# The second weight's quantization by partition scalars and DMA transposes, in an eight-core int8 feed-forward kernel

**Profiler page.** How to read it: one execution, slowest core, us unless ns; L and a number is a source line. 1 busy time by engine, 2 the same in 40 slices (tenths; PEclk the granted TensorE clock), 3 DMA queues, 4 the chain that set the end, 5 groups by cost and what they waited for, 6 DMA issues and landing times.

```text
span 276.9 us, 2952 instructions; the slowest of 8 cores (271.3 to 276.9 us)
## 1 busy us (share of the span) xinstructions
PE 255.1 (92%) x1132; PEld 184.9 (67%) x1138; DVE 185.5 (67%) x216; ACT 96.2 (35%) x123; POOL 21.5 (8%) x29
## 2 busy tenths in 40 slices
PE   1999999999998896996999958999999999999994
PEld 0788886688886685775887837888888554444441
DVE  1574629495974985967949769899938834444443
ACT  3553531147362261570541734521544510000000
POOL 0320003001101103011011011001000000000000
PEclk9999999999999999799899996999999999999999
DMA  6999954636296294493492771974108922222222
GB/s 156 311 308 315 312 191 119 207 92 228 77 272 185 76 296 159 121 323 127 174 307 89 244 212 76 311 219 116 38 2 252 352 81 78 76 76 76 78 76 76
DMA packets 17518, 47.64 MB, mean 172 GB/s; under 512 B 2080, under 2 KB 2080, under 8 KB 14944
## 3 DMA queue, kind: packets, MB, share of 16 engines
q1 hardware_dynamic: 17424, 47.19, 53.7%
q0 software_dynamic: 80, 0.26, 0.4%
HBM read 43.25 MB, written 4.19 MB: 171 GB/s over the span
## 4 chain that ended last, share of the span: by engine, by line
PE 57%; DVE 23%; DMA 18%; issue 0%; ACT 0%; SPq 0%; ACTq 0%
PE bank L561 20%; DMA w_raw<-w 16%; PE bank L478 10%; PE bank L479 10%; PE bank L480 10%; DVE w_ints L391 9%; DVE w_part L377 5%; DVE w_split L356 4%; DVE w_inverse L385 3%; PE bank L517 3%; DMA x_raw<-x_turned 2%; PE bank L547 1%; DVE w_scale L383 1%; PE bank L487 1%; PE bank L490 1%; PE bank L493 1%
## 5 line engine op out<-in xcount | busy, mean ns | idle before, releaser
L478 PE MATMUL bank<-w_split,x_split 128*128 128x512 f32 x252 | 101.1, 401 | 9.1 <-DVE w_split L356 8.9
L479 PE MATMUL bank<-w_split,x_split 128*128 128x512 f32 x252 | 99.8, 396 | 0.0
L480 PE MATMUL bank<-w_split,x_split 128*128 128x512 f32 x252 | 99.7, 395 | 0.0
L286 ACT ACTIVATE w_split<-w_raw 128x512 fp32r<-128x512 f32 x68 | 42.5, 629 | 79.0 <-PE bank L480 55.3
L478 PEld LDWEIGHTS bank<-w_split,x_split 128*128 128x128 f32 x252 | 48.5, 192 | 22.6 <-DVE w_split L356 11.8
L356 DVE TENSOR_TENSOR w_split<-w_raw,w_split 128x512 fp32r<-128x512 f32 x64 | 43.1, 674 | 26.2 <-ACT w_split L286 26.1
L561 PE MATMUL bank<-w_ints,y_turned 128*128 128x512 bf16 x250 | 55.1, 379 | 0.3
L480 PEld LDWEIGHTS bank<-w_split,x_split 128*128 128x128 f32 x252 | 48.4, 192 | 10.4
L479 PEld LDWEIGHTS bank<-w_split,x_split 128*128 128x128 f32 x252 | 48.6, 193 | 10.0
L377 DVE TENSOR_REDUCE w_part<-w_raw 128x128 f32<-128x2048 f32 x16 | 36.5, 2284 | 24.8 <-DMA w_raw<-w 24.8
L561 PEld LDWEIGHTS bank<-w_ints,y_turned 128*128 128x128 bf16 x256 | 24.9, 98 | 29.5
(11 more groups left out here) (42 smaller groups left out, 75.2 us busy)
## 6 DMA issues: line engine op xcount, KB each, us to landing
w_raw<-w SPq DMA_DIRECT2D x68, 256.0 KB, 5.1
w_raw<-w SPq DMA_DIRECT2D x16, 1024.0 KB, 7.1
x_raw<-x_turned SPq DMA_DIRECT2D x16, 256.0 KB, 8.6
x_again<-x SPq DMA_DIRECT2D x4, 1024.0 KB, 8.0
out<-result SPq DMA_DIRECT2D x16, 256.0 KB, 2.4
labels<-label SPq DMA_DIRECT2D x1, 0.5 KB, 5.5
a_raw<-lora_a,a_row POOLq DMA_INDIRECT x1, 8.3
```

The source lines that it names most:

```text
L286: copy(w_split[:, i % SPLIT, 0, :], w_raw[:, i % RAW, :], ACT.Copy).then_inc(w_high_ready, 1)
L478: mm(bank[:, :], x_split[:, t, 0, c, :], w_split[:, s, 0, :], start=c == 0, stop=False)
L479: mm(bank[:, :], x_split[:, t, 0, c, :], w_split[:, s, 1, :], start=False, stop=False)
L480: return mm(bank[:, :], x_split[:, t, 1, c, :], w_split[:, s, 0, :], start=False, stop=False)
```

**Timings so far.**

| what | value |
|---|---|
| time, median of 3 runs | 295.09 us (292.43 to 296.04) |
| span of the profiled execution, slowest core | 276.9 us (cores: 271.3 to 276.9) |
| TensorE (PE) busy | 255.1 us, 92% |
| VectorE (DVE) busy | 185.5 us, 67% |
| ScalarE (ACT) busy | 96.2 us, 35% |
| GpSimd (POOL) busy | 21.5 us, 8% |
| DMA | 47.64 MB, 53.7% of 16 engines' span, mean 172 GB/s |

**Computes.**

```python
# x: (8, 512, 2048) f32, one label per sample; weight, ffn weight: (2048, 2048) f32
y = einsum('bsd,od->bso', x, weight)
low = einsum('bsd,bdr->bsr', x, lora_A[label])           # rank 32
y = y + einsum('bsr,or->bso', low, lora_B_w) * 0.5

def quantize(x):                                          # per row
    amax = clip(max(abs(x), axis=-1, keepdims=True), 1e-8, None)
    scale = amax / 127
    return clip(round(x / scale), -128, 127).astype(int8), scale

w_int8, w_scale = quantize(ffn_weight)
y_int8, y_scale = quantize(y)
out = x + matmul(y_int8, w_int8.T) * y_scale * w_scale.T
```

**Change tried.** Each block of the second weight is loaded with an output column to a partition instead of an inner index to a partition. The column's scale is then one scalar of its partition, found by one reduction on VectorE; GpSimd has no part in it. The multiplication takes the inverse from that scalar and writes int16 into a buffer of its own; ScalarE makes bf16 of it in place; and a DMA transpose issued on SyncE's queue writes the block, turned, to where the matmuls read it. The scales of all columns go to a row in device memory and come back spread over all partitions. The table of pieces gives each pair of blocks 5 parts of the stream. The diff, with declarations of semaphores and a loop for pieces behind the stream left out:

```diff
@@ -42,14 +43,14 @@
     NQ = D // BANK
     PER_Q = BANK // P
     NB = D // P
-    PAIRS = C // 2
 
     x = nc.dram_tensor("x", [T, D], F32, kind="ExternalInput").ap()
     x_turned = nc.dram_tensor("x_turned", [C, P, T], F32, kind="ExternalInput").ap()
     label = nc.dram_tensor("label", [P, 1], I32, kind="ExternalInput").ap()
     w = nc.dram_tensor("w", [NQ * (C + 1), P, BANK], F32, kind="ExternalInput").ap()
     lora_a = nc.dram_tensor("lora_a", [L * P, C * R], F32, kind="ExternalInput").ap()
-    w2 = nc.dram_tensor("w2", [NB, P, PAIRS * P * 2], F32, kind="ExternalInput").ap()
+    w2 = nc.dram_tensor("w2", [NB, P, D], F32, kind="ExternalInput").ap()
+    w2_scale_row = nc.dram_tensor("w2_scale_row", [NB, P], F32, kind="Internal").ap()
     out = nc.dram_tensor("out", [T, D], F32, kind="ExternalOutput").ap()
 
 
@@ -67,26 +68,17 @@
     DOWN_AT = 12
 
 
-    pieces = [("top", 0), ("top", 1)]
+    y_tops_from = 3 * PARTS + SPLIT + 1
+    piece_at = {y_tops_from + t: ("y_top", t) for t in range(NT)}
     for j in range(0, NB, 2):
-        pieces += [("scale", j), ("mult", j), ("scale", j + 1), ("mult", j + 1)]
-        if j + 2 < NB:
-            pieces += [("top", j + 2), ("top", j + 3)]
-    y_tops_from = 3 * PARTS + SPLIT + 1
-    piece_at = {}
-    at = A_AT + 1
-    for piece in pieces:
-        while y_tops_from <= at < y_tops_from + NT:
-            piece_at[at] = ("y_top", at - y_tops_from)
-            at += 1
-        piece_at[at] = piece
-        at += 1
-    scaled_at = {piece[1]: i for i, piece in piece_at.items() if piece[0] == "mult"}
+        at = A_AT + 1 + j // 2 * 5
+        piece_at.update({at: ("top", j), at + 1: ("mult", j), at + 2: ("top", j + 1), at + 3: ("mult", j + 1)})
+    mult_at = {piece[1]: i for i, piece in piece_at.items() if piece[0] == "mult"}
 
     out_units = [(q, t) for t in range(NT) for q in range(2)] + [(q, t) for q in range(2, NQ) for t in range(NT)]
 
     with ExitStack() as ctx:
-        base = [16512]
+        base = [SCRATCH + 128]
 
         def sb(name, shape, dt, size):
             tensor = nc.alloc_sbuf_tensor_at(name, shape, dt, offset=base[0])
@@ -106,14 +98,15 @@
         quarter_bytes = C * BANK * 2
         w2_at = base[0]
         w2_ints = sb("w2_ints", [P, NQ, C, BANK], BF16, NQ * quarter_bytes)
-        w2_raw = sb("w2_raw", [P, 2, PAIRS, P, 2], F32, 2 * C * P * 4)
+        w2_raw = sb("w2_raw", [P, 2, D], F32, 2 * D * 4)
+        w2_whole = sb("w2_whole", [P, 2, D], I16, 2 * D * 2)
         w2_scale = sb("w2_scale", [P, D], F32, D * 4)
         ring_at = base[0]
         w_split = sb("w_split", [P, SPLIT, 2, BANK], F32R, SPLIT * 2 * BANK * 4)
         w_raw = sb("w_raw", [P, RAW, BANK], F32, RAW * BANK * 4)
         low_stack = sb("low_stack", [P, T], F32R, T * 4)
-        w2_part = sb("w2_part", [P, 2, P], F32, 1024)
-        w2_inverse = sb("w2_inverse", [P, P], F32, 512)
+        w2_own = sb("w2_own", [P, NB], F32, 64)
+        w2_inverse = sb("w2_inverse", [P, NB], F32, 64)
         ident_half = sb("ident_half", [P, P], BF16, 256)
         labels = sb("labels", [P, 1], I32, 32)
         a_row = sb("a_row", [P, 1], I32, 32)
@@ -210,8 +205,13 @@
             def load_w2(j):
                 if j >= 2:
                     sp.wait_ge(w2_scaled, j - 1)
-                sp.dma_start(w2_raw[:, j % 2, :, :, :].rearrange("p g n i -> p (g n i)"), w2[j]
-                             ).then_inc(w2_loaded[j % 2], DMA)
+                sp.dma_start(w2_raw[:, j % 2, :], w2[j]).then_inc(w2_loaded[j % 2], DMA)
+
+            def turn_w2(j):
+                q, m = divmod(j, PER_Q)
+                sp.wait_ge(w2_rounded, j + 1)
+                sp.dma_start_transpose(w2_ints[:, q, :, m * P:(m + 1) * P], w2_whole[:, j % 2, :].bitcast(BF16)
+                                       ).then_inc(w2_turned[j % 2], DMA)
 
             load_w(0)
             load_x(0)
@@ -231,6 +231,14 @@
                     load_w(i + RAW)
                 if piece_at.get(i, ("", 0))[0] == "mult" and piece_at[i][1] + 2 < NB:
                     load_w2(piece_at[i][1] + 2)
+                if piece_at.get(i - 3, ("", 0))[0] == "mult":
+                    turn_w2(piece_at[i - 3][1])
+                if i == y_tops_from + NT:
+                    sp.wait_ge(w2_own_ready, NB)
+                    sp.dma_start(w2_scale_row.rearrange("j p -> p j"), w2_own[:, :], allow_slow_non_contiguous=True).then_inc(w2_row_stored, DMA)
+                    sp.wait_ge(w2_row_stored, DMA)
+                    sp.dma_start(w2_scale[:, :], w2_scale_row.rearrange("j p -> (j p)").unsqueeze(0).to_broadcast([P, D])
+                                 ).then_inc(w2_scale_loaded, DMA)
             for t in range(NT):
                 sp.wait_ge(y_done, 3 * NT + t + 1)
                 sp.dma_start(x_again[t][:, :], x[t * P:(t + 1) * P, :]).then_inc(x_again_loaded[t], DMA)
@@ -265,10 +273,6 @@
             step.settle()
             nc.gpsimd.indirect_dma_start(out=a_raw[:, :, :].rearrange("p c r -> p (c r)"), out_offset=None, in_=lora_a,
                                          in_offset=bass.IndirectOffsetOnAxis(ap=a_row[:, 0:1], axis=0)).then_inc(a_loaded, DMA)
-            for j in range(NB):
-                pool.wait_ge(w2_part_ready, j + 1)
-                nc.gpsimd.partition_all_reduce(w2_scale[:, j * P:(j + 1) * P], w2_part[:, j % 2, :], P,
-                                               bass.bass_isa.ReduceOp.max).then_inc(w2_top_ready, 1)
 
         @block.scalar
         def _(act):
@@ -286,10 +290,8 @@
                 copy(w_split[:, i % SPLIT, 0, :], w_raw[:, i % RAW, :], ACT.Copy).then_inc(w_high_ready, 1)
 
             def w2_round(j):
-                q, m = divmod(j, PER_Q)
                 act.wait_ge(w2_scaled, j + 1)
-                ints = w2_ints[:, q, :, m * P:(m + 1) * P]
-                copy(ints, ints.bitcast(I16), ACT.Copy).then_inc(w2_ready, 1)
+                copy(w2_whole[:, j % 2, :].bitcast(BF16), w2_whole[:, j % 2, :], ACT.Copy).then_inc(w2_rounded, 1)
 
             def take_y(q, t):
                 act.wait_ge(y_done, q * NT + t + 1)
@@ -371,25 +370,20 @@
                 last.then_inc(low_stack_ready, 1)
 
             def w2_top(j):
+                at = slice(j, j + 1)
                 dve.wait_ge(w2_loaded[j % 2], DMA * (j // 2 + 1))
+                step(v.tensor_reduce(w2_own[:, at], w2_raw[:, j % 2, :], AX_X, ALU.max, apply_absolute_value=True))
+                step.settle()
+                v.tensor_scalar(w2_own[:, at], w2_own[:, at], EPS, 1.0 / Q_MAX, ALU.max, ALU.mult
+                                ).then_inc(w2_own_ready, 1)
+                dve.wait_ge(w2_own_ready, j + 1)
+                step(v.reciprocal(w2_inverse[:, at], w2_own[:, at]))
+
+            def w2_mult(j):
+                step.settle()
                 if j >= 2:
-                    dve.wait_ge(w2_top_ready, j - 1)
-                v.tensor_reduce(w2_part[:, j % 2, :], w2_raw[:, j % 2, :, :, :].rearrange("p g n i -> p n g i"),
-                                mybir.AxisListType.XY, ALU.max, apply_absolute_value=True).then_inc(w2_part_ready, 1)
-
-            def w2_scales(j):
-                scale = w2_scale[:, j * P:(j + 1) * P]
-                dve.wait_ge(w2_top_ready, j + 1)
-                step(v.tensor_scalar(scale, scale, EPS, 1.0 / Q_MAX, ALU.max, ALU.mult))
-                step.settle()
-                step(v.reciprocal(w2_inverse[:, :], scale))
-
-            def w2_mult(j):
-                q, m = divmod(j, PER_Q)
-                step.settle()
-                ints = w2_ints[:, q, :, m * P:(m + 1) * P].bitcast(I16).rearrange("p (g i) n -> p g i n", i=2)
-                v.tensor_tensor(ints, w2_raw[:, j % 2, :, :, :].rearrange("p g n i -> p g i n"),
-                                w2_inverse[:, :].unsqueeze(1).unsqueeze(1).to_broadcast([P, PAIRS, 2, P]), ALU.mult
+                    dve.wait_ge(w2_turned[j % 2], DMA * (j // 2))
+                v.tensor_scalar(w2_whole[:, j % 2, :], w2_raw[:, j % 2, :], w2_inverse[:, j:j + 1], None, ALU.mult
                                 ).then_inc(w2_scaled, 1)
 
             def y_top(t):
@@ -434,7 +428,7 @@
                 v.tensor_tensor(result[n % RESULTS][:, :], result[n % RESULTS][:, :], x_again[t][:, cols], ALU.add
                                 ).then_inc(result_ready, 1)
 
-            does = {"top": w2_top, "scale": w2_scales, "mult": w2_mult, "y_top": y_top}
+            does = {"top": w2_top, "mult": w2_mult, "y_top": y_top}
             for i in range(STREAM):
                 w_low(i)
                 if i < len(x_after):
@@ -459,6 +450,7 @@
             take_late(1)
             y_scales(3)
             late_ints(3)
+            dve.wait_ge(w2_scale_loaded, DMA)
             finish(0)
             take_late(2)
             finish(1)
@@ -552,7 +544,8 @@
                 q, t = out_units[n]
                 pe.wait_ge(y_early_taken, t + 1)
                 pe.wait_ge(y_late_taken, t + 1)
```

(24 more changed lines are left out.)

**Estimate beforehand.** TensorE was taken to set the pace, losing time through VectorE: 7 of 8.9 us of waits and 5 of 7 us of clock back, less 2 us for collisions, about 10 us, giving 285 us, range 276 to 308.

**After the run.** Slower: a run takes 8.8% more time than it did.

The change made the kernel slower: 321.0 us (319.4 to 329.0) against 295.2 us (292.4 to 296.0) beside it, a ratio of 1.088 with a 95% interval of 1.078 to 1.098. In the execution of 329.0 us two cores ran at a lower granted clock (0.89) than the others, and it is left out of the ratio. Beside the later experiments the kernel before took 281.8 and 278.6 us, while the changed kernel, run again there, took 320.6 us: a ratio of 1.147 (1.136 to 1.158). The profile of before has a span of 276.9 us. In every later run the time is 1.7 to 1.9 us above the longest span, so this profile belongs with the later comparison; the profile of after has 318.7 us. The 42 us between the two spans are what the traces can account for.

A forecast was written before the change was run, and what follows sets the result against it.

The forecast's parts named there:

- VectorE is relieved of about 30 us: VectorE's second-weight work: dropping 16 reciprocals of 953 ns saves about 15 us, multiplications at about 1.3 us another 15 us.
- The row it was estimated from: Profile row behind the multiplication's 1.3 us: one tensor operand, 477 ns for 512 elements, against 2279 ns for 2048.
- TensorE's waits through VectorE shrink from 8.9 to about 2 us, and most of the lost clock returns: TensorE's four waits for a weight slice's low half: 7 of 8.9 us back, plus 5 of 7 us of clock.
- The half on the clock: TensorE's lowered clock after gaps, 0.91, 0.94 and 0.89 in 80 us: 5 of about 7 us expected back.
- Each load has four parts, 11 us, from release to use: Second-weight block loads: four parts, 11 us, from release to use, where the old table gives three or two.
- A transpose of 0.5 MB may take 1.6 us of the DMA engines, and the ring of five slices holds against a moderate excess: DMA per block: 6.9 us less 5.3 us of loads leaves 1.6 us for the transpose; five slices buffer moderate excess.
- my strongest way to the other side: Transposes take 4 us or more, blocks 9.3 instead of 6.9 us over 38 parts: about 312 us; slower overall 0.30.
- The scratch row's stall fits in the ring: The scale row's trip through device memory: its stall was to be covered by the ring of five slices; no size given.

**Why the prediction was wrong.**

The prediction was 285 us, faster by 10 us, in a range of 276 to 308; the kernel took 321.0 us, slower. **The main cause is the order on SyncE's queue together with the scale row's store.** With each transpose issued one part earlier and ahead of the second-weight load, and nothing else changed, the kernel took 296.9 us instead of 320.6: 24 us. With the store of the scale row left out as well it took 278.7 us: another 18 us. Together that is the whole loss of 42 us against the kernel before, at 278.6 us. The kernel of 296.9 us was timed on another chip than the other three, where the kernel before took 281.8 us; by the ratios, 1.147, 1.051 and 1.002, the order is worth 27 us and the store 14. So each share is known to 3 or 4 us.

- **VectorE is relieved of about 30 us: right.** It was busy for 157.6 us instead of 185.5. The multiplication measured 1285 ns (1.3 us was estimated), and the reciprocals 164 ns instead of 953. The row it was estimated from, 477 ns for 512 elements, doesn't give it: four times that is 1.9 us. So that it came out so close is not earned by that row.
- **TensorE's waits through VectorE shrink from 8.9 to about 2 us, and most of the lost clock returns: failed.** The waits grew to 40.9 us. A wait for a weight slice charged to VectorE is a wait for whatever VectorE stands at, and it now stood at the multiplication, 66.4 us in all, until transposes had landed. The mean clock of the profiled core fell from 0.975 to 0.939, as stretches with gaps of TensorE also have a lower one: 0.84 to 0.94 from 90 to 185 us. The half on the clock came true once the queue's order and the store were out of the way: with the transposes earlier and no store the profiled core has 0.994.
- **Each load has four parts, 11 us, from release to use: this step failed most.** I counted the slack of the loads in parts, and did not follow the new transfer through SyncE's program; the sum has no term for it. There the transpose of block j-1 stands behind a load that waits for the multiplication of block j, and the multiplication of block j+1 needs that transpose. That closes a loop of 1.3 us of multiplication, up to 1 us to the issue, and a median of 8.6 us to the transpose's landing: 10.9 us a block, where TensorE needs 6.9. When the transpose no longer stood behind that load, VectorE's wait for transposes fell from 66.4 to 5.3 us with the same transfers, and a block took 8.5 us.
- **A transpose of 0.5 MB may take 1.6 us of the DMA engines, and the ring of five slices holds against a moderate excess: too small.** The hardware queue's share was 53.7% of 276.9 us before and 74.3% of 276.7 us with the transposes moved and no store: 205.6 - 148.7 = 57 us for 16 blocks, 3.6 us each, the spread row among them. With the 5.3 us of loads that is near 9 us of DMA for a block of 6.9 us. From 60.1 to 159.6 us in that kernel the transposes followed each other at 8.3 us, with DMA shares of 0.95 to 1.09. This is the likely reason why the relief of VectorE bought nothing even then: TensorE's waits of 13.5 us fall in that stretch, where ScalarE waits for loads (38.7 us in all). It was slowness of this kind, 4 us or more for a transpose, that my strongest way to the other side named, at 312 us; it gave the right sign, but it took throughput for the cause, where the order of the queue cost more. Its sum isn't closed either: 2.4 us more for each 2.5 of 38 parts are 36 us, or 321 us on top of 285, and it doesn't say what takes 9 us of that away. That 321 is the measured time is chance, since its mechanism was the smaller part.
- **The transpose's form matters less.** With plain copies of the same bytes in the same places the kernel took 311.5 us: 9 to 10 us less than with transposes, still far above the kernel before. The copies landed in 7.2 us, behind the same 1 MB load, and the loop took 9.8 us a block. What the form costs is time of the DMA engines: the hardware queue's share was 60.2% of 307.6 us with copies and 69.5% of 318.7 us with transposes, so 36 us or 2.3 us for each transpose more than for a copy.
- **The scratch row's stall fits in the ring: failed, 14 to 18 us.** The store took 18.8 us for 8 KB on the slowest core. I had thought of SyncE's standstill, and that is only a part: with the wait for the store moved behind the last loads the kernel took 321.6 us. One core of each pair (0/1, 2/3, 4/5, 6/7) then ended at 300 to 307 us, with a store of 14.5 to 14.8 us; on the other the store took 23.2 to 25.7 us, the last loads were issued earlier but landed no earlier, and it ended at 316 to 320 us. There TensorE comes back at half the clock: 0.50 from 242 to 250 us on the slowest core. In the changed kernel itself TensorE waited 6.9 to 13.5 us near the store on every core.

The chain of waits of the kernel after has the row as a term of its own (start us, us, what):

```profile
220.20 18.78 DMA w_scale_row<-w_own
239.00 0.34 SPq L240
239.38 5.46 DMA w_raw<-w
```

The kernel with the store has 53006 DMA packets and the one without it 50942. The 2064 fewer are all under 512 B and match the row's 2048 elements of 4 bytes, one packet each, and 16 more. The Trainium skill says the same in "DMA: Bandwidth & Descriptors", section "Rules for kernel authors": a transfer whose last dimension isn't contiguous becomes one descriptor per element. By that rule, the trace agrees.

On the transposes, the Trainium skill, "Advanced Engine Details and Errata", section "X-Bar Transpose (TRN2)", calls them as fast as regular DMAs, at 350 to 400 GB/s. An estimate from that page would give 1.3 to 1.5 us for 0.5 MB. The runs here differ, and they decide: the transfers cost some 3.6 us of all engines each beside the loads, the least busy landings seen had a median of 4.8 us (200 to 215 us of the kernel after), and no transpose was issued in less than 2.9 us.

What stays open: once the order is mended, SyncE's queue is nearly without gaps (a transpose occupies it for 5.6 to 6.4 us from 86 to 165 us of the kernel without the store) and the DMA engines are full at the same time; no run tells which of the two holds back the other. That the cores of a pair hold up each other's transfers during the store is read from the pairing of long and short stores and not tried by itself. Why the kernel before took 295.2 us beside the first timing and 279 to 282 us later, while the changed kernel stayed at 321, was not tried either. The prediction took its base from the slower of these and its rows from a trace of the faster kind; its gain of 10 us on 278.6 would have been 269 us.

**What to carry to other kernels.**

When a transfer is put between two stages that share a small ring of buffers, write down for it what stands ahead of it in its queue's program and what that waits for: two buffers overlap nothing if the transfer for one stands behind a load that waits for the other. Here the cure was to move two lines, worth 24 to 27 us. Lay small data that must cross partitions so that a DMA moves rows and not single elements, and don't put it on the queue that feeds the busiest engine just ahead of the last loads; moving only the wait helped one core of each pair and not the slowest. When a change shows nothing in the time of the slowest core, look at the spans of the others before calling its reason wrong. And count the added DMA work of a relief on a compute engine by its engine time and its issue time, not by its bytes.

**What the runs showed of the hardware.**

- A DMA transpose of a 128 x 2048 block of 2-byte elements occupied SyncE's queue for 2.9 to 7.7 us (median 6.1), where a plain copy of the same bytes occupied it for 0.47 us (median). The last three, with no second-weight load right ahead of them, took 3.1 to 3.4 us:

```profile
183.83 7.67 SPq L213 DMA_TRANSPOSE w_ints<-w_whole  x1
...
192.63 3.37 SPq L213 DMA_TRANSPOSE w_ints<-w_whole  x1
...
201.15 3.10 SPq L213 DMA_TRANSPOSE w_ints<-w_whole  x1
...
205.37 3.06 SPq L213 DMA_TRANSPOSE w_ints<-w_whole  x1
```

- A store of 2048 separate 4-byte elements to device memory, which every core makes for itself, took 12.7 to 13.2 us on one core of each pair and 17.8 to 21.4 us on the other. With the wait for it moved, 256 KB loads issued behind it landed in 12 to 25 us, and the one issued just ahead of it in 2.8 to 2.9 us on the cores with the short store but in 16.6 to 19.2 us on the others. The median of all such loads on that kernel's slowest core is 4.9 us.
- A plain 512 KB copy within on-chip memory, issued right behind a 1 MB load, landed in 7.2 us, about as late as a load of twice its size (6.4 us). The three with no such load in the 5 us ahead of them landed in 3.7 to 3.9 us: its place in the queue set its landing more than its size.
